# Normalising one row further ahead in a row scan, and the norm chain inside the forward transform

## What was changed

In the scan each quarter of a chunk is normalised one row earlier: during the first three rows of a chunk ACT does quarters 1 to 3 of the next chunk, and during the last row quarter 0 of the chunk after it. Quarter 0 still waits for the load of its chunk. In layers 1 and 3 the norm chain leaves its own block: its DVE part follows the statistics inside `forward`, its three matmuls stand behind the last folds, its square root ahead of the tile copies of group 14, and its sums lie in a PSUM bank of their own, so that five banks instead of six hold turned tiles. The two first fetches of mode weights are issued inside `forward`, one behind the last fold and one behind the transform along h. `norm` remains for layers 0 and 2.

```diff
--- before.py
+++ after.py
@@ -315,101 +315,101 @@
 
             return p * 2 if layer == 1 else PAIRS * 2 + p
 
-        def fetch_weights(eng, p, layer, t):
+        def fetch_weights(eng, p, layer, i):
 
             pack = r_pack if layer == 1 else k_pack
-            for u in range(2):
-                i = t * 2 + u
-                if t:
-                    eng.wait_ge(S("mixed"), weight_uses(p, layer) * 2 + i - 1)
-                eng.dma_start(RT[u][:, 0:pack.shape[2]], pack[i]).then_inc(S(f"weights_{u}"), 16)
+            if i >= 2:
+                eng.wait_ge(S("mixed"), weight_uses(p, layer) * 2 + i - 1)
+            eng.dma_start(RT[i % 2][:, 0:pack.shape[2]], pack[i]).then_inc(S(f"weights_{i % 2}"), 16)
...
+        NORM_LINKS = {0: 13, 1: 12, 2: 11, 3: 12}
+
+        def norm_vector(eng, p, layer, sums):
+
+            DV = NORM_LINKS[layer]
+            nmm = 3 if layer in (1, 3) else 2
+            pe_done, act_done = S(f"norm_pe_{layer}"), S(f"norm_act_{layer}")
+            ch = Chain(eng, S(f"norm_chain_{layer}"), p * DV, alone=True)
+            for e in range(2):
+                ch.link(eng.bn_aggr(mv[:, 2 * e:2 * e + 2], stats[:, e * NCH * 6:(e + 1) * NCH * 6]))
+            eng.wait_ge(pe_done, p * nmm + 1)
+            ch.link(eng.tensor_copy(gmean, sums[0]))
+            ch.link(eng.tensor_tensor(dmean, mv[:, 0:4:2], gmean, ALU.subtract))
+            ch.link(eng.tensor_tensor(dsq, dmean, dmean, ALU.mult))
+            ch.link(eng.tensor_tensor(pvar, dsq, mv[:, 1:4:2], ALU.add))
+            eng.wait_ge(pe_done, p * nmm + 2)
+            ch.link(eng.tensor_scalar(geps, sums[1], EPS, None, ALU.add))
+            eng.wait_ge(act_done, p + 1)
+            ch.link(eng.reciprocal(nscale, gstd))
...
+                ch.link(eng.tensor_scalar(row_shift[:, ds(p * 2, 2)], nshift, bias[2][:, :], None, ALU.add))
+                ch.link(eng.tensor_copy(row_scale[:, ds(p * 2, 2)], nscale))
+            else:
+
+                ch.link(eng.tensor_scalar(dcadd, gmean, -(H * W) ** 0.5 if layer == 1 else -float(H * W),
+                                          None, ALU.mult))
...
+                else:
+                    eng.tensor_scalar(wcs[:, 0:P], wc[:, :], nscale[:, 0:1], None, ALU.mult)
+                    ch.link(eng.tensor_scalar(wcs[:, P:2 * P], wc[:, :], nscale[:, 1:2], None, ALU.mult))
+                eng.wait_ge(pe_done, p * nmm + 3)
+                ch.link(eng.tensor_scalar(cbias[:, :], sums[2], bias[layer][:, :], None, ALU.add))
+            assert ch.n == DV
+
+        def norm_tensor(eng, p, layer, sums, n):
+
+            DV = NORM_LINKS[layer]
+            dch, pe_done = S(f"norm_chain_{layer}"), S(f"norm_pe_{layer}")
+            eng.wait_ge(dch, p * DV + (2, 6, 9)[n])
+            lhs, rhs = ((group, mv[:, 0:4:2]), (group, pvar), (wc, nshift))[n]
+            eng.matmul(sums[n], lhs[:, :], rhs, start=True, stop=True).then_inc(pe_done, 1)
+
+        def norm_scalar(eng, p, layer):
+
+            eng.wait_ge(S(f"norm_chain_{layer}"), p * NORM_LINKS[layer] + 7)
+            eng.activation(gstd, geps, ACT.Sqrt).then_inc(S(f"norm_act_{layer}"), 1)
 
         def norm(p, layer):
 
...
@@ -564,7 +564,8 @@
 
             NG = 16
             NT4 = 4 * NG
-            TB = 6
+            TB = 5
+            sums = [PS[:, 5, 8 * n:8 * n + 2] for n in range(3)]
             KM = MODE_K[layer]
             use = p if layer == 1 else PAIRS + p
...
@@ -582,9 +583,9 @@
                 return t % 4 // 2 * 8 + t // 8
 
             with nc.Block() as block:
-                if layer == 3:
-                    @block.sync
-                    def _(eng):
+                @block.sync
+                def _(eng):
+                    if layer == 3:
...
@@ -592,6 +593,16 @@
                                 dst = X[:, e * HW + k * 4 * CH:e * HW + (k + 1) * 4 * CH]
                                 eng.dma_start(dst.rearrange("p (c n) -> p c n", c=8), src)\
                                    .then_inc(fetched[e * 8 + k], 16)
+                    eng.wait_ge(fold, (use + 1) * NG)
+                    fetch_weights(eng, p, layer, 0)
+                    eng.wait_ge(hfold, use * 2 + 2)
+                    fetch_weights(eng, p, layer, 1)
+
+                @block.gpsimd
+                def _(eng):
+                    eng.wait_ge(vturn, (use + 1) * 8)
+                    stand_alone(eng)
+                    eng.memset(STAGE_B, 0.0)
 
                 @block.vector
                 def _(eng):
@@ -599,7 +610,11 @@
                         at, cols = tile_columns(t)
                         if layer == 3 and t % 8 in (0, 2):
                             eng.wait_ge(fetched[piece(t)], (p + 1) * 16)
-                        eng.bn_stats(stats[:, at * 6:at * 6 + 6], X[:, cols])
+                        last = eng.bn_stats(stats[:, at * 6:at * 6 + 6], X[:, cols])
+                    last.then_inc(S("stats_done"), 1)
+                    eng.wait_ge(S("stats_done"), use + 1)
+                    stand_alone(eng)
+                    norm_vector(eng, p, layer, sums)
                     for b in range(1, 8, 2):
                         eng.wait_ge(vturn, use * 8 + b + 1)
...
@@ -626,7 +641,7 @@
                         if g >= 4:
                             eng.wait_ge(v_copied, use * (NG // 2) + g // 2 - 1)
                         rhs = TURN[g % 2].rearrange("p (e n f) -> p e n f", e=2, f=P)
-                        o = PS[:, TB + g // 2 % 2, g % 2 * 256:g % 2 * 256 + 256]
...
@@ -637,10 +652,13 @@
                     for g in range(1, NG):
                         T(g)
                         F(g - 1)
+                        if g >= NG - 3:
+                            norm_tensor(eng, p, layer, sums, g - NG + 3)
                     F(NG - 1)
 
                     v1 = V1S.rearrange("p (n c) -> p c n", c=C)
                     eng.wait_ge(v_copied, (use + 1) * (NG // 2))
+                    eng.wait_ge(S(f"norm_chain_{layer}"), (p + 1) * NORM_LINKS[layer])
                     for c in range(C):
                         last = eng.transpose(PS[:, c // 4, c % 4 * P:(c % 4 + 1) * P], v1[:, c, :], ident[:, :])
                         if c % 4 == 3:
...
@@ -671,8 +689,10 @@
                             eng.wait_ge(fold, use * NG + g - 1)
                             if g % 2 == 1:
                                 m = g // 2 - 1
-                                eng.activation(V1S[:, m * CH:(m + 1) * CH], PS[:, TB + m % 2, :], ACT.Copy)\
+                                eng.activation(V1S[:, m * CH:(m + 1) * CH], PS[:, 6 + m % 2, :], ACT.Copy)\
                                    .then_inc(v_copied, 1)
+                        if g == NG - 2:
+                            norm_scalar(eng, p, layer)
                         for u in range(4):
                             t = 4 * g + u
...
@@ -734,8 +754,8 @@
                 if nchunk > 2:
                     @block.sync
                     def _(eng):
-                        for t in range(1, nchunk // 2):
-                            fetch_weights(eng, p, layer, t)
+                        for i in range(2, nchunk):
+                            fetch_weights(eng, p, layer, i)
 
                 @block.vector
...
@@ -962,8 +982,9 @@
                         for s in range(4):
                             for r in range(RR):
                                 h = (t * 4 + s) * RR + r
-                                if not (end and s == 3):
-                                    normalise(t * 4 + s + 1, (s + 1) % 4, t + (s + 1) // 4, r)
+                                ahead = s + (1 if r < RR - 1 else 2)
+                                if not (end and ahead > 3):
+                                    normalise(t * 4 + ahead, ahead % 4, t + ahead // 4, (r + 1) % RR)
                                 eng.wait_ge(row_added, h + 1)
                                 for g in range(G):
                                     if end and s == 3 and r == RR - 1:
@@ -976,6 +997,7 @@
                                                    ACT.Relu, bias=bias[2][:, :]).then_inc(relu[g], 1)
                     for part in range(RR):
                         normalise(0, 0, 0, part)
+                    normalise(1, 1, 0, 0)
                     with eng.Fori(0, NRC // 4 - 1) as t:
                         four(t, False)
                     four(NRC // 4 - 1, True)
@@ -1082,7 +1104,6 @@
             norm(p, 0)
             spline_layer(p)
             forward(p, 1)
-            norm(p, 1)
             mix(p, 1)
             inverse(p, 1)
             norm(p, 2)
@@ -1090,7 +1111,6 @@
         scan()
         with nc.Fori(0, PAIRS) as p:
             forward(p, 3)
-            norm(p, 3)
             mix(p, 3)
             inverse(p, 3)
             store_images(p)
```

More of the change, by code:

```diff
@@ new lines, in build_program @@
+        NORM_LINKS = {0: 13, 1: 12, 2: 11, 3: 12}
[15 more added lines that the diff above has]
+            ch.link(eng.reciprocal(nscale, gstd))
```

(41 more changed lines are left out.)

## The computation

```python
# layer 0: a cubic spline of each value, weights per channel
x = x + einsum('...ck,ck->...c', spline_bases(_gn(x), grid, 3), W)
# layer 1: cosine transform along w, Fourier transform along h, the lowest 32 x 32
# modes mixed over the channels with R, both transforms back, plus a product per pixel
x = x + relu(v_out + _gn(x) @ W.T + b)
# layer 2: a scan over the rows of an image
def step(carry, row):
    x = row + carry
    r = jax.nn.relu(conv_row(x) + b)        # 5 taps along w, 32 x 32 channels
    return (r, r)
x = x + scan(step, zeros, rows_of(_gn(x)))
# layer 3: a 2-D Fourier transform, the lowest 16 x 16 modes mixed, back again
x = x + gelu(x_filt + einsum('bhwc,co->bhwo', _gn(x), conv_w) + conv_b)
```

## The kernel as it stood

| what | value |
|---|---|
| median of the runs | 9317.86 us |
| the profiled execution's own time | 9315.69 us |
| its span in the profile | 9314.1 us |
| busy PE / DVE / ACT / POOL | 7547.6 / 6456.3 / 5532.2 / 620.5 us |
| PE granted clock, mean | 0.909 |
| scan, DVE L1003 (carry) x1024 | 767.9 us busy, 750 ns each; 340.2 us idle before, 194.3 of it on ACT L956 |
| scan, ACT L956 (normalise) x1024, four to a quarter | 528.9 us busy; 109.2 us idle before, all on the load |
| scan, POOL L1018 (add) x256 | 603.7 us busy, 2358 ns each |
| scan, load `images<-mid` x64 | 2048 KB each, 14.4 us from issue to landing |
| scan, store `scanned<-images` x64 | 2048 KB each, 7.6 us from issue to landing |
| forward, ACT L679 (tile copy) x1024 | 532.4 us busy, 604 ns each |

### Profiler output for the unedited kernel

The page is one execution under the profiler, slowest core; times in us unless marked ns, Lnnn a source line. Parts: engine busy times, 40 slices in busy tenths (PEclk is TensorE's granted clock), DMA queues, the critical chain, the costliest instruction groups (busy, mean ns, idle before and its releaser), DMA issues. The chain is left out here.

```text
span 9314.1 us, 176409 instructions
## 1 busy us (share of the span) xinstructions
PE 7547.6 (81%) x65184; PEld 3617.8 (39%) x65184; DVE 6456.3 (69%) x9378; ACT 5532.2 (59%) x6368; POOL 620.5 (7%) x279
## 2 busy tenths in 40 slices
PE   5976986995897797697698699588888787778877
PEld 2243243243334224224324323333333555555555
DVE  6966976885896796696697688567766455555554
ACT  5943962981892693495297288177776444444444
POOL 0000000000000000000000000045554000000000
PEclk9988997997998898898899899799999898889988
DMA  6826844953871881783584485267777233444432
GB/s 193 213 69 215 217 113 157 227 124 138 235 172 59 267 207 48 243 216 86 194 222 116 158 225 138 115 226 249 245 244 250 105 108 116 155 155 154 145 132 105
DMA packets 751561, 1572.75 MB, mean 169 GB/s; under 512 B 59280, under 2 KB 322704, under 8 KB 715920
## 3 DMA queue, kind: packets, MB, share of 16 engines
q1 hardware_dynamic: 750736, 1561.70, 55.8%
HBM read 1024.60 MB, written 536.87 MB: 168 GB/s over the span
## 5 line engine op out<-in xcount | busy, mean ns | idle before, releaser
L511 ACT ACTIVATE arena<-arena,spline_knots 128x2048 f32<-128x2048 f32 x1536 | 2971.8, 1997 | 273.6 <-DVE arena L471 273.3
L528 PE MATMUL ps<-arena,spline_weights 128*32 128x512 f32 x24576 | 2746.3, 596 | 130.6 <-ACT arena L511 130.6
L471 DVE TENSOR_SCALAR arena<-arena,spline_knots 128x2048 f32<-128x2048 f32 x1536 | 2060.0, 1343 | 332.4 <-PE ps L528 181.9
L528 PEld LDWEIGHTS ps<-arena,spline_weights 128*32 128x32 f32 x24576 | 749.5, 111 | 2046.2 <-issue 1602.6
L1031 PE MATMUL ps<-images,w_taps 128*128 128x512 f32 x2048 | 943.5, 607 | 211.6 <-DVE images L1003 211.6
L1003 DVE SCALAR_TENSOR_TENSOR images<-ps,small,images 64x512 f32<-64x512 f32 x1024 | 767.9, 750 | 340.2 <-ACT images L956 194.3
L839 PE MATMUL ps<-images,wc_scaled 128*128 128x512 f32 x2048 | 962.2, 610 | 36.6 <-ACT arena L855 23.5
L602 DVE BATCH_NORM_STATS2 stats<-images 128x6 f32<-128x512 f32 x1024 | 615.5, 678 | 197.6 <-DMA images<-scanned 195.0
L679 ACT ACTIVATE arena<-ps 128x512 f32<-128x512 f32 x1024 | 532.4, 604 | 308.4 <-PE ps L620 308.2
L1031 PEld LDWEIGHTS ps<-images,w_taps 128*128 128x128 f32 x2048 | 367.0, 190 | 787.4 <-issue 666.8
L620 PE MATMUL ps<-ident,images 128*128 128x128 f32 x4096 | 524.6, 284 | 165.6 <-DMA images<-scanned 150.1
(11 more groups left out here) (118 smaller groups left out, 7278.7 us busy)
## 6 DMA issues: line engine op xcount, KB each, us to landing
arena<-turned_x SPq DMA_DIRECT2D x2048, 256.0 KB, 4.8
arena<-in_x SPq DMA_DIRECT2D x512, 256.0 KB, 4.4
turned_x<-images SPq DMA_DIRECT2D x128, 1024.0 KB, 7.4
mid<-images SPq DMA_DIRECT2D x32, 4096.0 KB, 27.6
images<-mid SPq DMA_DIRECT2D x64, 2048.0 KB, 14.4
scanned<-images SPq DMA_DIRECT2D x64, 2048.0 KB, 7.6
images<-scanned SPq DMA_DIRECT2D x128, 1024.0 KB, 11.8
out<-arena SPq DMA_DIRECT2D x512, 256.0 KB, 3.4
```

The source lines that it names most:

```text
L471: eng.tensor_scalar(SQ[n % 4], U4[i % 3], ktab[:, at + d:at + d + 1], ktab[:, at + 3 + d:at + 4 + d], ALU.max, ALU.min).then_inc(clamped, 1)
L511: eng.activation(SQ[n % 4], SQ[n % 4], ACT.Square, bias=ktab[:, at + 8 + d:at + 9 + d]).then_inc(squared, 1)
L528: last = eng.matmul(PS[q * C:(q + 1) * C, i % 4 * 2 + part, :], diag[:, at:at + C], SQ[n % 4][:, q * SC:(q + 1) * SC], start=(d == 0 and p ...
```

## Measured

Change in run time: +1.3%.

The changed kernel takes 9439.55 us (9435.77 to 9449.07, four runs) against 9319.03 us of the kernel before (9293.23 to 9320.37, four runs). The ratio is 1.0134 with a 95% interval of 1.0116 to 1.0151: 1.3% slower, +120.5 us. The profiled execution took 9437.01 us, its span is 9435.3 us.

A forecast was written before the change was run, and what follows sets the result against it. The prediction took the scan's loop through the load, 21.02 us a chunk instead of 17.04, as the bound: 9318 + 243 for the scan - 77 for the joins = 9484 us, given as 9480 us, range 9430 to 9525.

The forecast's parts named there:

- DVE's wait for ACT's last quarter: In the scan, DVE's 2.81 us idle before each chunk should go: up to 2.4 us a chunk, 150 us in all.
- the loop through the load: In the scan, relu, add, store, load and quarter 0 must close in four rows: 21.02 us a chunk, +243 us.
- the load's landing: In the scan, ACT's wait for it ends 18.42 us after the relu; counted as latency that stays, not slack.
- the way to the other side: In the scan, the load lands sooner, its loop does not bind, both gains stand: 9091 us; chance 0.07 for faster.
- the 16 joins between forward and mix: Norm chain moves under forward's transposes: 16 x (7.8 - 3) = 77 us gained.
- the 3 us a join: At the joins, PE waits some 2 to 4 us because ACT holds four tile copies; 3 us deducted each.
- The second: At the joins, earlier weight fetches save little more, since mix's first multiply waited for DVE.
- the 7.8 us of the chain: At each join, the norm chain's time before mix starts, 613.79 - 606.01 = 7.8 us, expected to move under forward.
- its own sum of 9484: Whole kernel: 9318 + 243 - 77 = 9484 us, from the scan's loss and the joins' gain.

## Afterwards

### Why the prediction was right

The main cause: the change made the wait for a load part of a loop that the load itself hangs on. The scan works on chunks of four rows, and ACT normalises each chunk to come in four quarters, of which the first, quarter 0, waits for the chunk's load. The change puts quarter 0 one row earlier, but the load is not issued any earlier, because SP, the engine that issues the transfers, issues it behind the store of a chunk whose last row must first be added. ACT works in order, so quarter 0, with its wait for the load, now stands ahead of the relus of the current chunk's last row; those relus are what the next store and load hang on. This closes a loop of one chunk: relu, add, store and load issue, landing, quarter 0, relu. It takes 20.75 us in the chunk read from the trace and 21.17 us in the mean, where a chunk took 17.04 us before. With the scan's edit alone the kernel was 227.7 us slower (ratio 1.0247). With the change whole, but each load issued ahead of the store instead of behind it, the scan's length fell from 1335.5 to 1034.3 us and the kernel took 0.9842 of the time before.

Point by point:

- That DVE's wait for ACT's last quarter, 2.81 us a chunk, would go, a gain of up to 2.4 us a chunk if nothing else held: right. The wait fell from 194.3 us to 14.7 us in the whole scan. It was worth nothing by itself, because the new loop is longer than the old chunk. With the load issued ahead of the store the scan's first chunks, which no load held up, took 14.65 us each, 2.4 us less than 17.04.
- That the loop through the load must close in four rows instead of five, at 21.02 us a chunk, +243 us: right. The mean chunk took 21.17 us, and the scan grew by 243.9 us in the trace. The edit alone, timed in another series of runs, gave 227.7 us, so the exact hit is partly luck: the prediction took the load's time from one chunk, 14.51 us from issue to the quarter. The mean of that time is 14.71 us in the trace of the changed kernel and 14.34 us in that of the scan's edit alone, and over 60 chunks this makes the 21 us between the two scans, 1335.5 and 1314.7 us.
- That the load's landing takes the time of the transfers and holds no slack: right. From issue to landing it was 14.4 us in the median before and after, though the DMA engines moved 195 GB/s in the scan instead of 238. The store is issued about 0.6 us ahead of it and lands in 7.6 us. With the order exchanged in the changed kernel the load landed in 11.5 us and the store in 15.3. The Trainium skill, "DMA: Bandwidth & Descriptors", section "Queues, rings and completion order", states that each DMA engine consumes descriptors in ring order, but does not promise that they complete in it; in these traces the transfer that was issued first landed first both times.
- That the way to the other side, a load that comes sooner and both gains in full at 9091 us, would not come true: right for the change as it was made. With load and store exchanged the kernel took 0.9842 of the time before, 152.7 us less, of which the joins alone make 102.1 us. The scan became 57 us shorter than before and not 150: a loop over two chunks of store, then load, then quarter 0 holds it at 16.5 us a chunk.
- That the 16 joins between forward and mix would gain 77 us: too low. Moved alone they gained 102.1 us (84 to 114 by the interval). Two terms were mis-sized. The first is the 3 us a join that was taken off for PE's wait: forward grew by 2.0 us, of which one stall is 0.48 us and the three small matmuls 0.24 to 0.47 us each; PE had folds and transposes to do while ACT held its copies. The second was put at next to nothing: mix itself became shorter, by 1.0 us in layer 1 and 1.6 us in layer 3. In layer 3 a gap of 1.2 to 1.8 us in PE's multiplies is gone. Whether the earlier fetch of the weights did this is open: before the change the gap began some 16 us after the fetches were issued, and none of them took more than 7.0 us to land. Between forward's last transforms and mix's first operation 7.0 us went in layer 1 and 7.4 in layer 3, medians of eight pairs each, near the 7.8 us of the chain. 8 x (7.0 + 1.0 - 2.0) + 8 x (7.4 + 1.6 - 2.0) = 104 us.

The forecast of 9480 us, 4 us below its own sum of 9484, lay 40 us over the measured 9440 us. By the parts measured alone, the scan's loss was 15 us smaller than the 243 us and the joins' gain 25 us larger than the 77 us.

### What to carry to other kernels

Before moving a use of loaded data earlier, find what the load's issue waits for, and add up the whole circle from that event through the landing back to itself: if the consumer stands, on an in-order engine, ahead of the very work that frees the next load, the look-ahead shortens the time the load has and lengthens every turn. The wait for a load of some 0.6 us a chunk that stood in the trace before was a sign that the circle only just closed, even though removing that wait alone gained nothing (9300.71 us against 9299.94). Where a deeper look-ahead is wanted, issue the load as soon as its own buffer is free rather than behind an unrelated store in the same queue (9147.27 us here, with the changed scan), and see which transfer then sets the pace.

### What the hardware showed that was not expected

PE's clock fell in the scan, though the same matmuls were done. The mean granted clock was 1.00 over the scan before and 0.89 in the changed kernel, and the mean matmul took 671 ns instead of 607. The two lines below are the whole scan, before and after (columns: stretch, length, busy us and count of PE, PE weight load, DVE, ACT and POOL, granted clock, DMA share, GB/s):

```profile
6070.00:7162.00 1092.00, 941.22 (x2044) 366.25 (x2044) 767.51 (x1024) 821.50 (x1517) 599.06 (x254) 1.00 0.71 238
6012.00:7348.00 1336.00, 1049.43 (x2043) 405.33 (x2044) 767.51 (x1024) 807.80 (x1517) 598.65 (x254) 0.89 0.58 195
```

In PE's timeline of the changed kernel a chunk's matmuls run without a break, and then PE idles until ACT's relu releases it. In windows over one such chunk the clock is on its way up in the first, full in the next two, and at its lower level after the gap in which everything waits for the load:

```profile
6307.71 17.35 PE L1053 MATMUL ps<-images,w_taps 128*128 128x512 f32 x32 [4.92 <-ACT images L996]
6328.47 6.01 PE L1053 MATMUL ps<-images,w_taps 128*128 128x512 f32 x7 [3.40 <-ACT images L996]
```

```profile
6311.00:6317.00 6.00, 6.00 (x12) 2.40 (x11) 3.94 (x6) 4.01 (x9) 2.65 (x2) 0.79 0.98 350
6317.00:6321.00 4.00, 4.00 (x11) 1.41 (x9) 3.34 (x5) 2.79 (x6) 2.77 (x2) 1.00 0.82 237
6321.00:6325.00 4.00, 4.00 (x10) 1.35 (x8) 3.22 (x5) 0.00 (x0) 1.65 (x1) 1.00 0.82 285
6325.00:6329.00 4.00, 0.60 (x2) 0.50 (x2) 1.50 (x2) 3.23 (x7) 0.00 (x0) 0.77 0.00 2
6329.00:6332.00 3.00, 3.00 (x4) 1.01 (x3) 0.00 (x0) 3.00 (x7) 2.35 (x1) 0.50 0.00 0
```

1.00 is the level of 2.4 GHz, 0.50 that of 1.2 GHz; a weight load took 0.19 us at the one and 0.34 us at the other. PE had run 17.35 us without a break before, and then idled 3.40 us. In this chunk it cost nothing: no step of PE lies on the loop of 20.75 us, and DVE, which takes up PE's results, was through at 6326.61 us, 1.1 us before the relus of the loop started at 6327.75. But it is a second price that a longer wait brings, and the margin is small. The Trainium skill, "TensorE: Matmul & The Clock Gate", section "HAM oscillation — how this bites in real kernels", describes such a fall when PE idles in waits for DMA. This trace agrees, with 0.50 in the window after the wait; PE waited for ACT here, and ACT for the load.

The load's time from issue to landing hardly depended on how busy the DMA engines were over the scan (14.4 us at 238 and at 195 GB/s), but went with what was issued next to it: it was 9.8 us in the kernel before once the store no longer stood 0.6 us in front of it, and 11.5 us in the changed kernel with the store 1.0 us behind it.
